# Expert results scattered to token order from the expert stage, plain loads in the second attention

### What is the reference?

```
h = x @ W + position                                  # 29 -> 128
h = h + retention(layernorm(h))                       # 8 heads, group norm, gate, W_O
h = h + ffn(layernorm(h)):                            # 6 experts, one per token
        e = argmax(h @ w_gating)
        gate1 * (gelu(layernorm(h)*gamma @ w1[e]) @ w2[e])
h = h + attn(layernorm(h)):                           # one head, softmax over the queries
        q, k, v = x @ Wq.T + bq, ...;  softmax(q @ k.T / scale, axis=1) @ v
h = h + ffn(layernorm(h)):                            # one of 16 experts per SEQUENCE
        e = argmax(mean(x) @ Wg + bg);  gate * (x @ We[e] + be[e])
```

### What does the change do?

Rows of `xs_dram` get a 129th column with the token's number (1.0, which is no valid number, in the padding). Stage two copies it out with each tile and scatters the result rows with two indirect DMAs on GpSimd to `yt_dram`, which is in token order; its loops are unrolled and its input and output buffers are three instead of two. Stage three loads from `yt_dram` with plain DMAs from SyncE. The slot arithmetic and what it needed are gone. In stage three TensorE runs `route` behind weighted sum 5 instead of ahead of it, and `expert` behind the next sequence's first score product and the last weighted sum; VectorE takes the first maximum ahead of `output`. In stage one the five projection weights and `center` come over ScalarE's queue with a semaphore of their own.

```diff
-        m.xs_dram = nc.dram_tensor("xs_dram", (ROWS, P), F32, kind="Internal").ap()
-        m.ys_dram = nc.dram_tensor("ys_dram", (NET * ET, P), F32, kind="Internal").ap()
+        m.xs_dram = nc.dram_tensor("xs_dram", (ROWS, XW), F32, kind="Internal").ap()
+        m.yt_dram = nc.dram_tensor("yt_dram", (TILES * P, P), F32, kind="Internal").ap()
...
# phase1, gpsimd
+                    pool.tensor_copy(send[g][:, :, P].bitcast(U32), token[:, bass.ds((u - 2) * GT, GT)])
...
# phase1, scalar
+            for dst, src in ((wq, t["L0_attn_W_Q"]), (wv, t["L0_attn_W_V"]), (center, cst["center"]),
+                             (wk, t["L0_attn_W_K"]), (wg, t["L0_attn_W_G"])):
+                act.dma_start(dst[:, :], src).then_inc(proj_done, 16)
...
# phase1, tensor and vector, n == -1 (the wait for const_done moves to n == 0)
-                    pe.wait_ge(const_done, 16 * N_CONST)
+                    pe.wait_ge(proj_done, 16 * 5)
...
# phase1, vector
-                    dve.tensor_copy(m.choice[:, tiles], choice[:, :])
...
-                    dve.tensor_copy(m.row[:, bass.ds((u - 2) * GT, GT)], row_f[:, :])
...
# phase2: the slot arithmetic on gpsimd is gone; sync loses the stores
+        @block.gpsimd
+        def _(pool):
+            def tokens(j):
+
+                loaded(pool, j)
+                need(pool, y_st[(j - NY - 1) % NY], 16 * RS * ((j - NY - 1) // NY + 1))
+                pool.tensor_copy(to[j % (NY + 1)][:, :], xe[j % NX][:, :, P].bitcast(U32)).then_inc(S["to"], 1)
+
+            for j in range(NET + 1):
+                if j < NET:
+                    tokens(j)
+                if j > 0:
+                    pool.wait_ge(S["y_sb"], j)
+                    pool.sem_inc(passed, 1)
+                    pool.wait_ge(S["to"], j)
+                    pool.sem_inc(passed, 1)
+                    for s in range(RS):
+                        pool.indirect_dma_start(
+                            out=m.yt_dram, in_=y_sb[(j - 1) % NY][:, s, :], in_offset=None,
+                            out_offset=bass.IndirectOffsetOnAxis(ap=to[(j - 1) % (NY + 1)][:, s:s + 1], axis=0),
+                            bounds_check=TILES * P - 1, oob_is_err=False).then_inc(y_st[(j - 1) % NY], 16)
...
# phase3, sync: ahead of the weights
+            for hf in halves:
+                sp.dma_start(half(back[0], hf).rearrange("p (a d) -> p a d", a=HT),
+                             yt_t[0][:, HT * hf:HT * hf + HT, :]).then_inc(back_ld0[hf], 16)
...
             for u in range(B):
+                if u + 2 < B:
+                    sp.wait_ge(S["h20"] if u == 0 else S["h2"], 2 if u == 0 else u)
+                    sp.dma_start(back[u % 2][:, :].rearrange("p (a d) -> p a d", a=TPB), yt_t[u + 2]
+                                 ).then_inc(back_ld[u % 2], 16)
...
# phase3, gpsimd: gather() is gone
-            gather(0)
-            gather(1)
...
# phase3, tensor
                 if prv:
                     av(u - 1, 7)
+                if u > 1:
+                    expert(u - 2)
                 if cur:
                     scores(u, 1)
...
                     scores(u, 7)
+                if cur:
+                    av(u, 5)
                 if prv:
                     route(u - 1)
                 if cur:
-                    av(u, 5)
                     av(u, 6)
-                if prv:
-                    expert(u - 1)
+            expert(B - 1)
...
# phase3, vector
+                if cur:
+                    top(u, 0)
                 if u > 1:
                     output(u - 2)
                 if cur:
-                    top(u, 0)
                     top(u, 1)
```

More of the change, by code:

```diff
@@ L65 @@
 N_FIRST = GT + 1
-N_CONST = 22
+N_CONST = 18
+XW = P + 1
+NO_TOKEN = 1.0
 POS0 = GT * LP
@@ L96, in constants @@
         "before": t[:, None] < t[None, :],
+        "token": (P * np.arange(TILES)[None, :] + t[:, None]),
         "expert_no": np.broadcast_to(np.arange(E0)[None, :], (P, E0)),
@@ L144, in tower @@
         m.top = sb("top", [P, TILES, 8])
[L145 to L148, removed]
+        m.token = sb("token", [P, TILES])
         m.gate = sb("gate", [P, TILES])
         m.next_row = sb("next_row", [P, E0])
-        m.zeros = sb("zeros", [P, SPARE * ET // P, P])
+        m.zeros = sb("zeros", [P, SPARE * ET // P, XW])
         m.tile_e = sb("tile_e", [P, NET], I32)
@@ L242, in phase1 @@
     row_f = sb("row_f", [P, GT])
+    token = sb("token_u", [P, TILES], U32)
     row_i = [sb(f"row_i{i}", [P, GT], U32) for i in (0, 1)]
-    send = [sb(f"send{i}", [P, GT, P]) for i in (0, 1)]
+    send = [sb(f"send{i}", [P, GT, XW]) for i in (0, 1)]
     xn3 = sb("xn3", [P, GT, P])
@@ L253, in phase1 @@
     names = ("xt_ps xt_sb h0_ps h0 bn1 st1 ln1 r1 nm1 xn xnT_ps x_hi xnT_sb x_lo w_parts proj_ps proj_sb q_in q_head "
-             "kv_ps k_out v_pad score prob pv st_ps tmp state cen var_ps lvar rstd "
+             "kv_ps k_out v_pad score prob pv st_ps tmp state cen var_ps rstd "
              "t1 t2 silu wo_ps h1 bn2 st2 ln2 r2 nm2 inv2 xn2 x2T_ps x2T_sb v3 ln3 r3 xn3 xnn "
@@ L267, in phase1 @@
     ends = sb("ends", [P, E0])
-    starts = sb("starts", [P, E0])
     skip = sb("skip", [P, E0])
@@ L281, in phase1 @@
     den = sb("den", [P, TILES])
-    ended, differences, exps, steps = (
-        sem("p1_" + n) for n in ("ended", "differences", "exps", "steps"))
+    ended, differences, exps, steps, tokens = (
+        sem("p1_" + n) for n in ("ended", "differences", "exps", "steps", "tokens"))
     def valid(n, k):
@@ L295, in phase1 @@
     const_done = sem("p1_const")
+    proj_done = sem("p1_proj_w")
     zero_first = sem("p1_zero_first")
@@ L306, in _ @@
                       (head_mask, cst["head_mask"]), (same_head, cst["same_head"]),
-                      (center, cst["center"]), (average, cst["average"]),
-                      (wq, t["L0_attn_W_Q"]), (wk, t["L0_attn_W_K"]), (wg, t["L0_attn_W_G"]),
+                      (average, cst["average"]),
                       (wo, t["L0_attn_W_O"]), (before, cst["before"]), (expert_no, cst["expert_no"]),
-                      (m.next_row, cst["region"]), (region, cst["region"]), (tile_no, cst["tile_no"])]
-            assert N_CONST == len(consts) + 5
+                      (m.next_row, cst["region"]), (m.token, cst["token"]), (region, cst["region"]), (tile_no, cst["tile_no"])]
+            assert N_CONST == len(consts) + 4
             sp.dma_start(ident[:, :], cst["ident"]).then_inc(first_done, 16)
@@ L322, in _ @@
                 sp.dma_start(dst, src).then_inc(const_done, 16)
-            sp.dma_start(wv[:, :], t["L0_attn_W_V"]).then_inc(const_done, 16)
             sp.dma_start(gn_w[:, :], t["L0_attn_gn_weight"].unsqueeze(1)).then_inc(const_done, 16)
@@ L357, in _ @@
             pool.drain().then_inc(zero_first, 1)
-            for dst in (wgate, v_pad[0], v_pad[1], m.zeros, onehot):
+            for dst in (wgate, v_pad[0], v_pad[1], onehot):
                 pool.memset(dst[:], 0.0)
             pool.memset(ones_bf[:, :], 1.0)
+            pool.memset(m.zeros[:, :, 0:P], 0.0)
+            pool.memset(m.zeros[:, :, P], NO_TOKEN)
             pool.memset(lg[:, :, :], NO_EXPERT)
@@ L364, in _ @@
             pool.wait_ge(const_done, 16 * N_CONST)
+            pool.tensor_copy(token[:, :], m.token[:, :]).then_inc(tokens, 1)
+            pool.wait_ge(tokens, 1)
             def scatter(u, o, c):
@@ L409, in step @@
                         pool.wait_ge(m.s_scattered[g], 16 * GT * (half - 1))
-                    pool.tensor_tensor(send[g][:, :, :], xn3[:, :, :], gamma_b[:, :].unsqueeze(1).to_broadcast([P, GT, P]),
+                    pool.tensor_copy(send[g][:, :, P].bitcast(U32), token[:, bass.ds((u - 2) * GT, GT)])
+                    pool.tensor_tensor(send[g][:, :, 0:P], xn3[:, :, :], gamma_b[:, :].unsqueeze(1).to_broadcast([P, GT, P]),
                                        ALU.mult).then_inc(S["xnn"], 1)
@@ L474, in step @@
                 nxt, cur, prv, prv2 = (valid(n, k) for k in (1, 0, -1, -2))
+                if n == 0:
+                    pe.wait_ge(const_done, 16 * N_CONST)
                 if cur:
@@ L652, in step @@
                     act.wait_ge(S["var_ps"], u)
-                    act.activation(lvar[:, :], ps_g[:, :], ACT.Ln, bias=eps[:, 0:1]).then_inc(S["lvar"], 1)
-                    act.wait_ge(S["lvar"], u)
+                    act.activation(lvar[:, :], ps_g[:, :], ACT.Ln, bias=eps[:, 0:1]).then_inc(S["rstd"], 1)
+                    act.wait_ge(S["rstd"], 2 * u - 1)
                     act.activation(rstd[:, :], lvar[:, :], ACT.Exp, scale=-0.5).then_inc(S["rstd"], 1)
@@ L773, in step @@
                 if n == 0:
+                    dve.wait_ge(const_done, 16 * N_CONST)
                     dve.wait_ge(zero_done, 1)
@@ L807, in step @@
                 if prv:
-                    dve.wait_ge(S["rstd"], u)
+                    dve.wait_ge(S["rstd"], 2 * u)
                     dve.scalar_tensor_tensor(t1[:, :], cen[:, :], gn_w[:, 0:1], rstd[:, :],
```

(126 more changed lines are left out.)

### Where does the old version spend its time?

The page is one execution under the profiler, slowest core; times in us unless marked ns, Lnnn a source line. Parts: engine busy times, 40 slices in busy tenths (PEclk is TensorE's granted clock), DMA queues, the critical chain, the costliest instruction groups (busy, mean ns, idle before and its releaser), DMA issues. The chain is left out here.

```text
span 890.0 us, 16056 instructions
## 1 busy us (share of the span) xinstructions
PE 750.8 (84%) x4614; PEld 516.9 (58%) x4615; DVE 612.3 (69%) x1897; ACT 411.8 (46%) x885; POOL 406.3 (46%) x339
## 2 busy tenths in 40 slices
PE   3999888888889888871799999169998998999983
PEld 1555555555555555551799999145665665666643
DVE  1579899999999898864355554366866757758643
ACT  2355665556655555571343434133544434344332
POOL 1555666666766666654200000577447366433010
PEclk9999999999999999985799999589999999999996
DMA  6300000000000000002122222410010110100001
GB/s 183 92 4 4 16 15 12 14 14 14 14 14 14 14 12 10 10 18 60 55 79 73 77 77 66 152 36 24 0 48 13 36 48 3 46 24 1 24 17 31
DMA packets 53518, 32.61 MB, mean 37 GB/s; under 512 B 14580, under 2 KB 49768, under 8 KB 53352
## 3 DMA queue, kind: packets, MB, share of 16 engines
q1 hardware_dynamic: 49384, 23.75, 9.5%
q0 software_dynamic: 4096, 8.40, 3.1%
HBM read 17.45 MB, written 14.68 MB: 36 GB/s over the span
## 5 line engine op out<-in xcount | busy, mean ns | idle before, releaser
L385 POOL TENSOR_TENSOR q_head<-qT,head_mask 128x1024 f32<-128x1024 f32 x64 | 120.9, 1900 | 104.7 <-ACT qT L596 101.6
L1442 ACT ACTIVATE p_prob<-p_ps_s,p_top_n 128x1024 f32<-128x1024 f32 x64 | 71.4, 1116 | 158.7 <-PE p_ps_a L1307 115.2
L1307 PE MATMUL p_ps_a<-p_prob,p_xs 128*128 128x512 f32 x256 | 120.3, 596 | 5.5 <-DVE p_xs L1535 5.4
L437 PE MATMUL ps_s<-q_head,kT 128*128 128x512 f32 x256 | 122.6, 602 | 0.3 <-POOL q_head L385 0.3
L1527 DVE TENSOR_REDUCE p_top_n<-p_ps_s 128x1 f32<-128x1024 f32 x64 | 77.9, 1217 | 37.4 <-PE p_ps_s L1297 37.3
L751 DVE TENSOR_TENSOR prob<-ps_s,decay 128x512 f32<-128x512 f32 x128 | 82.7, 681 | 8.4 <-PE ps_s L437 7.7
L373 POOL DMA_INDIRECT xs_dram<-send,row_i x64 | 64.1, 1002 | 24.8 <-issue 13.1
L1046 PE MATMUL ps_y<-w,hid 128*128 x592 | 72.0, 275 | 0.0
L1307 PEld LDWEIGHTS p_ps_a<-p_prob,p_xs 128*128 128x128 f32 x256 | 45.1, 190 | 45.4 <-issue 37.6
L1223 POOL DMA_INDIRECT back<-ys_dram,slots x64 | 62.6, 979 | 19.2 <-issue 18.3
L608 ACT ACTIVATE xn<-h,nm,r 128x128 f32 (+1 forms) x128 | 52.7, 483 | 39.5 <-DVE nm L725 39.3
(11 more groups left out here) (242 smaller groups left out, 1821.9 us busy)
## 6 DMA issues: line engine op xcount, KB each, us to landing
xe<-xs_dram SPq DMA_DIRECT2D x37, 128.0 KB, 2.1
ys_dram<-y_sb SPq DMA_DIRECT2D x37, 128.0 KB, 1.9
out<-p_o_sb SPq DMA_DIRECT2D x16, 256.0 KB, 2.5
w<-in_L_ffn_w SPq DMA_DIRECT2D x12, 256.0 KB, 5.1
xs_dram<-send,row_i POOLq DMA_INDIRECT x64, 2.3
back<-ys_dram,slots POOLq DMA_INDIRECT x64, 2.5
p_be<-in_L_ffn_be SPq DMA_DIRECT2D x1, 1024.0 KB, 9.1
x_sb<-in_x SPq DMA_DIRECT2D x16, 58.0 KB, 2.0
```

The lines of the kernel that those rows point to most:

```text
L385: pool.tensor_tensor(q_head[c % 2][:, :, :], qT[g][:, c * P:(c + 1) * P].unsqueeze(1).to_broadcast([P, H, P]), head_mask[:, :].unsqueeze(2 ...
L437: pe.matmul(ps_s[half][:, :], kT[g][:, c * P:(c + 1) * P], q_head[c % 2][:, 4 * half:4 * half + 4, :], start=True, stop=True).then_inc(S[" ...
L1307: mm = pe.matmul(half(ps_a, hf), xs[kt % 2][:, :], half(prob[kt % 2], hf), start=(kt == 0), stop=(kt == TPB - 1))
L1442: act.activation(prob[kt % 2][:, :], ps_s[kt % 2][:, :], ACT.Exp, bias=top_n[:, kt:kt + 1], accum_out=sum_s[:, kt:kt + 1]).then_inc(S["exp ...
```

### How long did it take before?

| | |
|---|---|
| time, median of 3 | 892.47 us |
| the profiled execution: its time, its span | 892.23 us, 890.0 us |
| busy: TensorE, VectorE, ScalarE, GpSimd | 750.8, 612.3, 411.8, 406.3 us |
| TensorE busy from 22 to 395 us (stage one) | 332.5 of 373 us |
| TensorE busy from 425 to 570 us (most of stage two, and the join) | 131.5 of 145 us |
| TensorE busy from 610 to 890 us (stage three) | 247.1 of 280 us |
| one sequence of stage three (line 1370 at 653.66 and at 688.76) | 35.1 us |

### Faster or slower?

Change in run time: +5.1%.

The changed kernel takes 938.67 us (median, 937.68 to 942.14), the kernel before beside it 892.59 us: a ratio of 1.0511, 95% interval 1.0487 to 1.0536. That is 46 us slower where 6 us faster was forecast, with a range that ended at 892 us.

The account below looks back on a forecast made before the run. TensorE was taken to set the pace in all three stages. The terms summed as 892.5 - 4.2 - 1 - 1.5 + 1.5 - 0.8 - 0.5 = 886.0 us; the forecast was 886.5, range 881 to 892.

Parts of the forecast that it names:

- the join: Between stages two and three: stage two ends 2 to 3 us later for two scatters; net cost about 1.5 us.
- The return behind the join: Start of stage three without gathers: the weights' product comes first, put back 1 to 1.5 us; 1.3 us return.
- The first sequence: Stage three: adding the experts' results no longer stands behind sixteen gathers; 1 to 2 us gained.
- The new order in stage three: Second attention: a weighted-sum product runs in TensorE's wait for the router's mean; some 0.6 us each, 4.2 us over seven sequences.
- the tail: End of stage three: expert product behind the last weighted sum covers the wait for its copy; about 1 us.
- Stage two: Expert stage: no change expected; two scatters, 2.6 us, fit into a tile's 3.7 us of TensorE.
- the rival that was named: Scatters, waits and token copy exceed a tile's 3.7 us on GpSimd, giving 898 us; chance of slower 0.12.
- The start and stage one: Start loses the 0.83 us value weights waited on constants; dropped VectorE copies in stage one give under 1 us.

### Why was the prediction wrong?

**Main cause, missed altogether: the plain loads of stage three are issued too late.** The prediction priced the loads only at the join, and took every later sequence to be as fast as before or faster. In the changed kernel SyncE stores the output of sequence u before it issues the load for sequence u+3. That output exists only once sequence u+2 has begun, and VectorE is ready for the sum of sequence u+3 1.8 us after the load is issued (668.46 against 666.65 in the sequence followed). The load takes 4.2 us to land and GpSimd's gate and sum another 4.3 us, so VectorE waits 7.06 us on the mean, five times (35.3 us). With nothing changed but these loads put ahead of the stores, the kernel took 897.5 us instead of 938.67: 41 of the 46 us lost. The gathers they replaced had stood in GpSimd's own queue, behind nothing but its arithmetic, and had been summed a sequence ahead. The diff shows the error: the new load stands in one loop with the waits for the outputs, and the prediction did not follow when each iteration of that loop is reached. The Trainium skill, PSUM — Partial Sum Buffer, section Engine vs sequencer instructions, has the queues of ScalarE, VectorE and GpSimd as strictly first in, first out. VectorE's rows agree: the third maximum of that sequence, whose scores were there by 668.2 us, ran at 676.96, right behind the statistics that waited.

**A stalled sequence costs more than its wait.** The five stalled sequences took 42.7 us on the mean, against 34.5 us with the loads in time: 8.2 us for a wait of 7.06. The busy times of one stretch suggest why; behind the stretch and its length stand TensorE, its weight loads, VectorE, ScalarE and GpSimd busy, then the granted clock. Around one stall, and at the same times in the kernel with early loads:

```profile
675.00:683.40 8.40, 3.51 (x5) 1.51 (x5) 7.90 (x34) 1.72 (x4) 1.89 (x3) 0.61 0.00 0
```

```profile
675.00:683.40 8.40, 7.60 (x24) 4.08 (x23) 8.26 (x37) 2.93 (x6) 4.03 (x4) 1.00 0.01 3
```

TensorE stood for 6.8 us, and the granted clock of the stretch was 0.61 on the mean, that is mostly at 1.2 of its 2.4 GHz. Over all sequences the weighted sums took 638 ns each instead of 598. The Trainium skill, TensorE: Matmul & The Clock Gate, part 1, has the same two levels and the lower one after idleness; this trace agrees, with 0.61 around a stand of 6.8 us. No run parts the clock's share from the rest of the stall.

**The join: the right place, a third of its size.** The prediction had stage two end 2 to 3 us later, for the issue of two scatters behind the last tile. It ended 8.1 us later (10.74 us from the start of the last tile's copy instead of 2.68). The issues and landings of the scatters make 3.4 us of that. 4.7 us are the drain with which GpSimd ends the block: 8.84 us with scatters under way, 0.32 us when it had issued none. With early loads and without this drain the kernel took 892.17 us, 5.3 us less than with it.

**The return behind the join: mis-sized, 0.5 us instead of 1.3.** Without the gathers the first addition of the experts' rows was to come earlier, and it did: the two additions began 8.9 and 12.4 us into stage three instead of 10.6 and 14.5. But the first score product came at 24.9 us instead of 25.3. The 1.6 us between went into one small VectorE instruction of the second half, the shift of the layer norm. In the changed kernel it ran while GpSimd multiplied the rows of sequence 1, which one plain load had brought; the last row below is the same instruction in the kernel before, where GpSimd was still issuing gathers:

```profile
584.40 1.89 POOL L1225 TENSOR_TENSOR back<-back,gate 128x1024 f32<-128x1024 f32 x1 [15.59 <-DMA back<-yt_dram]
584.51 1.80 DVE L1538 TENSOR_SCALAR p_nm<-p_nm 128x4 f32<-128x4 f32 x1
```

```profile
578.75 0.17 DVE L1548 TENSOR_SCALAR p_nm<-p_nm 128x4 f32<-128x4 f32 x1
```

In all four other kernels with plain loads an instruction of this shift takes 1.57 to 1.74 us instead of 0.16, and ends with the multiplication. No run moved the multiplication away.

**The first sequence: priced at 1.5 us, worth 0.1.** The prediction had the sum of the experts' rows freed from standing behind sixteen gathers. With the plain loads and the old order, from the first score product to the router's first exponential it was 66.9 us with the loads late, as before (66.86 against 66.93), and 68.0 with the loads early, at a granted clock of 0.97. Neither kernel shows the gain.

**The new order in stage three: right per sequence, not in the tail.** The prediction let one weighted sum run in TensorE's wait for the router's mean, for 0.6 us in each of seven sequences, and gave 1 us for the expert product in the tail, 5.2 us together. Between two kernels with early loads a sequence went from 35.1 us to 34.5, as forecast. The tail gave nothing: from the sixth sequence's exponential in the router to the end it was 61.6 us with the new order, 61.5 with the old one. That the times differ by 5.4 us (902.89 to 897.5), near the 5.2 forecast, is in part luck, since the old order's trace has 1.7 us more in one sequence, at a granted clock of 0.95. From the first score product to the end the kernel before took 303.8 us, and the one with early loads and no drain 300.7: 3.1 us for the order and the first sequence together, where 6.7 were forecast. With late loads the same order costs 9.7 us (928.98 to 938.67). It puts the expert product behind the next sequence's first scores, so the output is stored later against the statistics that wait for the load behind it: the stall grows from 2.5 to 7.06 us.

**Stage two: forecast as unchanged, 2.3 us longer.** GpSimd did keep pace (ahead of the scatters it stood idle for 57.8 us, 44.5 of them for the tiles), so the rival that was named (scatters slower than a tile) did not happen. But a load of rows now waits until GpSimd has copied out the tokens, behind its scatters, and TensorE waited for rows six times instead of twice. Without the first of these waits that is 1.5 us in all instead of 0.4; the rest of the 2.3 us stays open, and no run changed this wait. The start and stage one gave 2.6 us where 1.3 were forecast. The value weights' wait of 0.83 us is gone, but the first transposes came 0.7 us later, so that 0.4 us of it was left; where the other 2.2 us come from stays open.

What remains of the change with the loads in time and no drain is a tie: 892.17 us against 892.97, a ratio of 0.9984 (0.9969 to 0.9999).

### What carries over to other kernels?

When a DMA moves to another queue, write down that queue's program with the time at which each of its waits ends, one iteration at a time: a load behind a store that waits for a result of this iteration is late by design, however much slack the load itself seems to have. Put prefetches ahead of stores, and check the first consumer on an engine that works in order, since all that stands behind it waits too. And before GpSimd is given DMAs near the end of a block, look at what its drain takes there; a semaphore wait for the landings may already be all the order that is needed.

### What was not expected of the hardware?

- GpSimd's drain at the end of a block took 8.84 us in the changed kernel, with its last scatter issued 1.7 us after the drain's recorded start, and outlasted all landings, which SyncE had waited for, by 5 us. At the end of stage one it took 8.95 us in the kernel before and 9.34 in the changed one. Whether it can be left out there was not tried.
- A small VectorE instruction of 0.17 us took 1.80 us while a GpSimd multiplication of 1.89 us ran, and ended with it. With late loads and the old order this hit the scaling of a tile in each of five sequences (1.57 to 1.91 us), in front of TensorE. The rows show it only as things that happen together.
- The change of order saves up to 5.4 us with the loads in time and costs 9.7 us with them late: the two parts of the change cannot be priced apart from each other.
